# Recommender tower with a CIN on one core: the loads, a split and two copies of the prologue in another order

**Profile.** One profiled execution on the slowest core, in us unless ns is written; L12 is line 12 of the kernel. 1 busy time (PEld: TensorE's weight loads), 2 busy tenths in 40 slices (PEclk: granted clock), 3 DMA queues, 4 the chain that ended last, 5 costly groups with the idle time before them and its releaser, 6 DMA issues.

```text
span 247.3 us, 5239 instructions
## 1 busy us (share of the span) xinstructions
PE 150.9 (61%) x2250; PEld 123.6 (50%) x2250; DVE 102.2 (41%) x344; ACT 68.6 (28%) x165; POOL 78.8 (32%) x90
## 2 busy tenths in 40 slices
PE   7733112211111111221998399998999999998896
PEld 7611001000000000100364399987899989997795
DVE  7650000000420000000699929997799579950000
ACT  4411010000000000100226747033641564156413
POOL 5777777777777777710000000000000000000000
PEclk9965555555555555555599859999999999999999
DMA  7822593000000010000000002100110012002100
GB/s 221 216 65 50 145 253 88 13 13 12 13 12 13 13 13 13 13 5 0 3 0 1 0 5 46 45 0 3 29 59 4 3 20 67 6 3 38 52 3 0
DMA packets 8760, 9.64 MB, mean 39 GB/s; under 512 B 2881, under 2 KB 7743, under 8 KB 8433
## 3 DMA queue, kind: packets, MB, share of 16 engines
q1 hardware_dynamic: 5566, 7.94, 10.9%
q0 software_dynamic: 2624, 1.35, 4.7%
q10 hardware_dynamic: 548, 0.04, 0.2%
HBM read 8.28 MB, written 1.04 MB: 38 GB/s over the span
## 4 chain that ended last, share of the span: by engine, by line
PE 40%; another core or an unknown queue 28%; issue 11%; DVE 9%; ACT 7%; DMA 3%; ACTq 1%; DVEq 0%
PE h2y L763 7%; PE ring L719 5%; PE h2y L768 4%; PE ring L747 3%; DVE l L567 3%; PE ring L667 3%; ACT mix L893 3%; DMA rows<-in_L_rec_b 3%; PE h2y L817 2%; PE ring L727 2%; PE ring L684 2%; ACT r L911 2%; PE ring L687 2%; PE ring L720 2%
## 5 line engine op out<-in xcount | busy, mean ns | idle before, releaser
L363 POOL DMA_INDIRECT emb<-in_tbl,idx x82 | 78.0, 951 | 26.4 <-issue 24.7
L667 PE MATMUL ring<-w1s,w2t 128*128 128x211 f32 x52 | 24.4, 578 | 81.8 <-issue 64.4
L667 PEld LDWEIGHTS ring<-w1s,w2t 128*128 128x128 f32 x52 | 12.0, 284 | 93.7 <-issue 74.0
L441 DVE COPY vh_in<-mix 128x42 f32<-128x42 f32 (+3 forms) x6 | 1.5, 247 | 97.8 <-issue 49.5
L893 ACT COPY mix<-ring 128x211 f32<-128x211 f32 x26 | 8.5, 337 | 101.0 <-remote 70.6
L763 PE MATMUL h2y<-t_in,v_in 128*128 128x128 f32 x208 | 24.0, 275 | 1.1 <-ACT t_ac L936 1.1
L763 PEld LDWEIGHTS h2y<-t_in,v_in 128*128 128x128 f32 x208 | 23.8, 192 | 1.4 <-ACT t_ac L936 1.2
L719 PE MATMUL ring<-r,l 64*64 64x52 f32 x512 | 20.3, 237 | 4.9 <-ACT r L911 3.7
L719 PEld LDWEIGHTS ring<-r,l 64*64 64x64 f32 x512 | 18.5, 151 | 7.2 <-issue 4.4
L720 PE MATMUL ring<-r,l 64*64 64x52 f32 x512 | 20.3, 237 | 0.0
L928 ACT COPY t_in<-ring 128x416 f32<-128x416 f32 x32 | 15.2, 529 | 14.5 <-PE ring L720 14.5
(11 more groups left out here) (141 smaller groups left out, 225.1 us busy)
## 6 DMA issues: line engine op xcount, KB each, us to landing
w2t<-in_L_rec_W SPq DMA_DIRECT2D x1, 1664.0 KB
emb<-in_tbl,idx POOLq DMA_INDIRECT x82
octet<-in_octet_ids SPq DMA_DIRECT2D x1, 1125.0 KB
wt<-in_W_top SPq DMA_DIRECT2D x2, 512.0 KB
small_tbl<-in_tbl SPq DMA_DIRECT2D x8, 125.0 KB
gram_scratch<-t_in SPq DMA_DIRECT2D x4, 169.0 KB
gram<-gram_scratch SPq DMA_DIRECT2D x4, 126.0 KB
w<-in_L_rec_W SPq DMA_DIRECT2D x1, 338.0 KB
```

Of the source, the lines that this page charges most:

```text
L363: pool.indirect_dma_start(out=emb[:, g, f * K:(f + 1) * K], out_offset=None, in_=a[f"tbl_{f}"][:, :], in_offset=bass.IndirectOffsetOnAxis( ...
L667: last = pe.matmul(ps[:, 0:MIX], w2t[:, c, :], w1_of[c // NH], start=True, stop=True)
```

**Starting point.**

| quantity | value |
|---|---|
| time, median of 3 (lowest, highest) | 250.21 us (249.68, 251.71) |
| the profiled execution: time, span | 249.37 us, 247.3 us |
| mean granted TensorE clock | 0.765 |
| PE, PEld busy | 150.9, 123.6 us |
| VectorE, ScalarE, GpSimd busy | 102.2, 68.6, 78.8 us |
| share of the chain by engine: PE, unknown, issue, VectorE, ScalarE | 40%, 28%, 11%, 9%, 7% |

**Reference program.**

```
e = stack([tbl_f[ids[:, f]] for f in range(26)], axis=1)       # 512 x 26 x 32
x1 = einsum('bik,bjk,hij->bhk', e,  e, W1) + b1                # h = 128
x2 = einsum('bik,bjk,hij->bhk', x1, e, W2) + b2                # h = 128
z  = sum(concat([x1, x2], axis=1), axis=-1)                    # 512 x 256
h  = concat([z, dense_ctx], axis=1)                            # 512 x 272
h  = relu(h @ W_top1 + b_top1)                                 # 512
h  = relu(h @ W_top2 + b_top2)                                 # 256
y  = h @ W_top3                                                # 512 x 1
```

**Modification.** Two loads of ids and the loads of the small tables are each parted into rows 0 to 119 and rows 120 to 124. The first ids, the place ids and the later half of the small tables are issued after W2 has landed. The second batch of loads is issued when all three parts of group 0's gathers have landed, not the first part alone; the ids of groups 2 and 3 have a load and a semaphore of their own, last in the queue. The transpose of the bias rows ("small") stands behind the 26 products. Two of ScalarE's fillings of R for group 0 stand one block earlier. VectorE's low split of the context rows stands in group 1, between build_a and the second pick.

```diff
@@ -82,6 +82,7 @@
 T_AT = tuple(range(0, NB, 2)) + tuple(range(NB, TB))
 OCT = 8
 OR = 1000 // OCT
+OM = 120
 M1, M2 = D1 // P, D2 // P
 
 
@@ -220,6 +221,7 @@
         y_out = sem("y_out")
         octet_first = sem("octet_first")
         octet_rest = sem("octet_rest")
+        octet_last = sem("octet_last")
         place_loaded = sem("place_loaded")
         small_a_in = sem("small_a_in")
         small_b_in = sem("small_b_in")
@@ -235,9 +237,9 @@
         def cut(count, most):
             return [(j, min(most, count - j)) for j in range(0, count, most)]
 
-        pre = [("ctx", 0, 0), ("small", 0, 0)]
+        pre = [("ctx", 0, 0)]
         pre += [("mix", x, 1) for x in range(NF)]
-        pre += [("wg", 0, 0)]
+        pre += [("small", 0, 0), ("wg", 0, 0)]
         EARLY = len(pre)
         pre += [("v_ac", j, n) for j, n in cut(NH, 4)]
         pre += [("v_in", j, n) for j, n in cut(NH, 4)]
@@ -252,7 +254,7 @@
 
             return [m for i, m in enumerate(picks(g + 1)) if OH_AT[g][i] == n] if g < G - 1 else []
 
-        R_FILL_AT = [at[b] for b in (("v_in", 0, 4), ("v_in", NH + 4, 4), ("v_in", NF - 1, 1))]
+        R_FILL_AT = [at[b] for b in (("v_in", 0, 4), ("v_in", NH, 4), ("v_in", NH + 8, 4))]
 
         turns = [("pre", n) for n in range(len(pre))]
         for g in range(G):
@@ -315,20 +317,29 @@
             sp.dma_start(idx[:, :, :], a["ids"].rearrange("(g p) f -> p g f", p=P)).then_inc(ids_in, 16)
             sp.dma_start(w1[:, :, :], a["L0_rec_W1"]).then_inc(w1_in, 16)
             sp.dma_start(w2t[:, :, :], a["L0_rec_W2"]).then_inc(w2_in, 16)
-            sp.dma_start(octet[0:OR, 0:OH_FIRST, :, :], a["octet_ids"][:, 0:OH_FIRST, :, :]).then_inc(octet_first, 16)
+            sp.wait_ge(w2_in, 16)
+            sp.dma_start(octet[0:OM, 0:OH_FIRST, :, :], a["octet_ids"][0:OM, 0:OH_FIRST, :, :]).then_inc(octet_first, 16)
+            sp.dma_start(octet[OM:OR, 0:OH_FIRST, :, :], a["octet_ids"][OM:OR, 0:OH_FIRST, :, :]).then_inc(octet_first, 16)
             sp.dma_start(place_in[:, :, :], a["place_ids"]).then_inc(place_loaded, 16)
 
             def load_tables(half, done):
                 for i in half:
-                    sp.dma_start(small_tbl[0:OR, i, :], a[f"tbl_{OH[i]}"].rearrange("(r a) d -> r (a d)", a=OCT)).then_inc(done, 16)
+                    rows_in_octets = a[f"tbl_{OH[i]}"].rearrange("(r a) d -> r (a d)", a=OCT)
+                    sp.dma_start(small_tbl[0:OM, i, :], rows_in_octets[0:OM, :]).then_inc(done, 16)
+                    sp.dma_start(small_tbl[OM:OR, i, :], rows_in_octets[OM:OR, :]).then_inc(done, 16)
 
             load_tables(OH_B, small_b_in)
-            sp.wait_ge(gathered[0][0], 16 * rows_of(0, *PARTS[0]))
-            sp.dma_start(octet[0:OR, OH_FIRST:NP, :, :], a["octet_ids"][:, OH_FIRST:NP, :, :]).then_inc(octet_rest, 16)
+            for part in (1, 2):
+                sp.wait_ge(gathered[0][part], 16 * rows_of(0, *PARTS[part]))
+            some = slice(OH_FIRST, OH_OF[2])
+            sp.dma_start(octet[0:OM, some, :, :], a["octet_ids"][0:OM, some, :, :]).then_inc(octet_rest, 16)
+            sp.dma_start(octet[OM:OR, some, :, :], a["octet_ids"][OM:OR, some, :, :]).then_inc(octet_rest, 16)
+            sp.dma_start(wt1c_in[:, :], a["ctx_rows"]).then_inc(wt1c_loaded, 16)
             load_tables(OH_A, small_a_in)
-            sp.dma_start(wt1c_in[:, :], a["ctx_rows"]).then_inc(wt1c_loaded, 16)
             sp.dma_start(wt1[:, :, :], a["W_top1"][0:2 * P, :].rearrange("(c p) n -> p c n", p=P)).then_inc(wt_in, 16)
             sp.dma_start(wt2[:, :, :], a["W_top2"].rearrange("(c p) n -> p c n", p=P)).then_inc(wt_in, 16)
+            sp.dma_start(octet[0:OM, OH_OF[2]:NP, :, :], a["octet_ids"][0:OM, OH_OF[2]:NP, :, :]).then_inc(octet_last, 16)
+            sp.dma_start(octet[OM:OR, OH_OF[2]:NP, :, :], a["octet_ids"][OM:OR, OH_OF[2]:NP, :, :]).then_inc(octet_last, 16)
 
             for g in range(G):
                 sp.wait_ge(t_out, TB * g + NB)
@@ -494,7 +505,7 @@
                 dve.wait_ge(iota_ready, 2)
                 dve.tensor_copy(iota_pf[:, :], iota_p[:, :]).then_inc(octet_step, 1)
                 dve.tensor_copy(iota_af[:, :], iota_a[:, :]).then_inc(octet_step, 1)
-                dve.wait_ge(octet_first, 16)
+                dve.wait_ge(octet_first, 32)
                 to_one_hot(0, OH_FIRST, 3)
                 dve.wait_ge(place_loaded, 16)
                 dve.tensor_scalar(place_in[:, :, :], place_in[:, :, :], OCT - 1, None, ALU.bitwise_and).then_inc(octet_step, 1)
@@ -509,8 +520,7 @@
 
             def one_hot_of(g, end, step):
 
-                if g == 1:
-                    dve.wait_ge(octet_rest, 16)
+                dve.wait_ge(octet_rest if g == 1 else octet_last, 32)
                 to_one_hot(OH_OF[g], OH_OF[end], step)
 
             def pick(g, c):
@@ -625,12 +635,13 @@
             build_b(0)
             one_hot_of(1, 2, 7)
             split_wt1c_high()
-            split_wt1c_low()
             for g in range(1, G):
                 if g == 2:
                     one_hot_of(2, G, 8)
                 pick(g, 0)
                 build_a(g)
+                if g == 1:
+                    split_wt1c_low()
                 pick(g, 1)
                 build_b(g)
 
@@ -733,10 +744,10 @@
                 for n in some:
                     if n == OH_OF[0]:
                         pe.wait_ge(onehot_ready, 1)
-                        pe.wait_ge(small_b_in, 16 * len(OH_B))
+                        pe.wait_ge(small_b_in, 32 * len(OH_B))
                     if n == OH_OF[1]:
                         pe.wait_ge(onehot_ready, 2)
-                        pe.wait_ge(small_a_in, 16 * len(OH_A))
+                        pe.wait_ge(small_a_in, 32 * len(OH_A))
                     if n == OH_OF[2]:
                         pe.wait_ge(onehot_ready, 3)
                     if g > 0:
@@ -917,6 +928,7 @@
                     for c in range(2):
                         act.copy(w1xc[:, c * HALF:c * HALF + NX], w1x[c]).then_inc(w1x_copied, 1)
                 take_out(n)
+            act.wait_ge(pre_out, at[("small", 0, 0)] + 1)
             act.mul(kb[:, :], cols[:, 8:10], float(K)).then_inc(kb_ready, 1)
             act.wait_ge(kb_ready, 1)
 
```

**Forecast.** The prediction took the first half to be bound by the 26 products and their copies, not loads, and summed 250.2 - 0.9 - 1.0 + 1.3 = 249.6 us, range 243.0 to 253.5.

**Effect.** Run time went up by 1.3%.

The changed kernel took 251.74 us (median of 10 runs, 251.06 to 253.46), the kernel before 249.52 us on the same chip (10 runs, 246.62 to 254.16). The difference of these medians is 2.2 us. The ratio, taken only over the executions within 1.5% of their kernel's fastest (7 of the kernel before, all 10 of the changed one), is 1.0128 with a 95% interval of 1.0083 to 1.0172, so the changed kernel is slower, clear of the noise but by less than 2%. The profiled execution took 251.30 us, its span is 249.3 us, 2.0 us more than before.

The account below looks back on a forecast made before the run.

Parts of the forecast that it names:

- The kernel is bound in its first half by the 26 products, not by loads.: From about 20 to 115 us, products of W2 with mixed W1 and their copies bind; postponed loads have much slack.
- The bias transpose moves behind the products: -0.9 us.: Prologue: bias transpose and its DMA wait (0.23 and 0.65 us) leave the first product's path, -0.9 us if W2 has landed.
- ScalarE's last filling precedes two copies: -1.0 us.: Group 0, before the first cube block: R's 1.45 us filling goes ahead of two copies totalling 1.07 us, about -1.0 us.
- The low split is up to +2.0 us, of which I take 1.3 as felt.: Group 1, between build_a and the next pick: split lands on VectorE's gapless chain, up to +2.0 us, 1.3 counted.
- The strongest way to a slower kernel: the periods of the products stretch, and the split is felt in full, 253 us.: Prologue: moving the second load batch may stretch four periods by 0.7 us, split felt fully, 253 us; over 1% slower: 0.24.

**Why the prediction was wrong.**

The main cause of the slower kernel is VectorE's low split of the context rows, which the change moves into group 1. It was free where it stood and costs 3.1 to 3.3 us where it stands now: from group 1's first lookup to group 2's first lookup the kernel before took 24.3 us, the changed kernel 27.4 us, and the changed kernel with the split back alone 24.1 us. The prologue's end came 1.35 us later as well; about one microsecond of that lies at the new place of the bias transpose, by the rows, without a run that separates it. Against these stands a gain of 1.6 us from the sooner fillings of R, and 0.8 us more inside group 0's first block in this pair of traces. Together these are the 2.0 us between the two traces. Between the executions that the ratio compares it is 3 us (1.28%); the traces don't show the rest.

- **"The kernel is bound in its first half by the 26 products, not by loads."** Right, though what holds the products are GpSimd's gathers: with the gathers held back the 26 products took 9.5 us and not 106 us. With the loads alone as changed, the products' train ended within 0.2 us of before. The second batch of loads moved 120 and 177 GB/s in the two windows of 11 us that begin at 21 and 32 us before, and 119 and 178 GB/s in those that begin at 32 and 43 us after, so parting 125 rows in 120 and 5 shows no gain in it. The Trainium skill, in "DMA: Bandwidth & Descriptors", section "Why a DMA increments its semaphore by 16 and not by 1", says that a hardware-issued DMA uses the largest number of engines up to 16 that divides the slowest dimension of both sides; by that, 125 rows would go over 5 engines and 120 rows over 15 (an estimate from the page). No run here counts the engines of one load, and the rates above don't show the gain that this would suggest.
- **"The bias transpose moves behind the products: -0.9 us."** It failed, and with its sign. The first product started only 0.17 us sooner, as it then waited for W2, and the end of the prologue came 1.35 us later. The 26 products run beside GpSimd's gathers and slowly; in six of seven traces this slow stretch ended 12.8 to 13.6 us after the last gather was issued, whatever the start had been; in the seventh the products were done before. Behind that end TensorE had the bias transpose and then the transposes of W1 ("wg") still to do, and the next stage began 1.54 us after it, 1.78 us with the split back; with the bias transpose in front it began 0.48 us after it, and 0.82 us with the loads alone as changed. That is about +1 us for the new place. With the transpose put back alone the stage began at the same time as in the changed kernel (120.55 against 120.52 us), but there the products were further behind when the slow stretch ended, so that run neither confirms nor refutes it. The term was put in the sum for the start of a stage, without asking what sets its end.
- **"ScalarE's last filling precedes two copies: -1.0 us."** Right in kind and too small: from group 0's first lookup to its first cube block it was 17.6 us before and 15.9 us after, -1.6 us, and with the fillings put back 17.6 us again. In this pair of traces the block itself, at a higher clock (0.63 against 0.50 on average), was 0.8 us shorter too; with the fillings put back it ran at 1.00, so that part can't be laid to the fillings.
- **"The low split is up to +2.0 us, of which I take 1.3 as felt."** This is the step behind the largest loss, and put right by itself it turns the sign of the sum (-0.9 - 1.0 + 3.1 = +1.2 us). All 2.0 us were felt, since VectorE ends last from group 1's first pick to group 2's one-hots, and 1.1 us came on top that the prediction didn't have: TensorE waited 2.63 us instead of 1.18 us before group 1's first block, and its granted clock then fell from 1.0 (2.4 GHz) to 0.5 (1.2 GHz) for about three microseconds. With ten idle products put into that wait the clock stayed at 1.0 and the stage was 1.13 us shorter. The Trainium skill, "TensorE: Matmul & The Clock Gate", section "What's actually happening", says that the throttled state is the default and activity releases it; the traces agree, with the clock at 1.00 throughout once the wait was filled. The discount from 2.0 to 1.3 us rested on nothing: the chain of waits had shown VectorE without a gap there, and all of the work put in there was felt.
- **"The strongest way to a slower kernel: the periods of the products stretch, and the split is felt in full, 253 us."** Half of it came true. With the loads alone as changed only one period stretched from 4.9 to 5.6 us and a later one shrank by as much; the split was felt in full, and more.

With the terms as the two traces have them (+1.35 for the end of the prologue, -2.4 for the fillings and the block behind them, +3.1 for the split) the sum is 249.5 + 2.0 = 251.5 us, where 251.74 us were measured. The +1.35 us is the least certain of them: four kernels whose programs are the same up to that point reached it at 116.2, 120.1, 120.4 and 120.5 us. In the early one the products had got four further before their steps grew to 5.6 us (the eleventh was copied at 32.4 us, in the changed kernel at 56.0 us), and the last was copied at 115.0 us, before the slow stretch ended in any of the other traces. What decides how far they get in one execution stays open.

**What to carry to other kernels.**

Before work is moved to give one engine relief, look in the chain of waits at both places: where VectorE waited for others the split was free, where it ran without a gap the split counted in full, and TensorE, which waited for it, lost its clock too, which here added half of the cost again. Where another process sets the end of a stage (here the gathers that of the 26 products), count what still has to run behind that end: work taken from the start and put there can cost more than it gave. When a kernel's times scatter as much as the effect, compare the lengths of stages between marks of the traces; here the stage from group 1's to group 2's first lookup told the split's 3 us in three traces against three, where medians of four runs didn't.

**What the runs showed of the hardware.**

TensorE was slowed strongly while GpSimd issued indirect DMAs one after another, and that, not its arithmetic, sets the length of this kernel's first half. Before, the 26 products ran from 9.75 to 115.94 us, in steps that grew from 1.4 to 5.6 us; with the gathers held until they were done they took 9.5 us. The slowness then fell on later work of TensorE, so the kernel gained 5 us in the medians (242.8 us in 2 runs against 247.9 us in 7 that spread from 241.7 to 249.9 us) and not the 63 to 88 us that the expectation had. It ended 12.8 to 13.6 us after the issue of the last gather in the seven traces that show its end, though that gather was issued at 123.19 us in this kernel and near 105 us in the others. GpSimd kept its pace in both (0.95 us for one gather, one every 1.25 us). It doesn't set in at once: with the gathers held, TensorE still ran its products of 128 x 512 in 0.5 us each between 25 and 29 us beside them. VectorE (4.78 us before a row at 53.78 us) and ScalarE (11.20 us before one at 59.04 us) stood idle in that kernel too, so the slowness isn't shown to be TensorE's alone. Which resource is shared isn't shown, nor whether the bulk loads that ran when the slowness set in (in both kernels) are needed to start it; a run without those loads wasn't tried.

The granted clock after a wait isn't fixed by the wait's length: group 0's first block ran at 0.50 after a wait of 3.71 us in the kernel before, and at 1.00 after one of 3.72 us with the fillings put back.
